# The second expert's rows of a token tile added by GpSimd, as a multiplication and an addition, in place of one VectorE instruction

## The chip, the cores and the metric

The kernel runs on one core of a Trainium2 chip. The metric is the time of one execution on the device, in microseconds (us). TensorE (PE), VectorE (DVE), ScalarE (ACT), GpSimd (POOL) and SyncE (SP) each serve a queue of their own in order; they wait for each other by semaphores.

## The reference, cut to what matters

Two layers work on 2048 tokens of 256 features. The part around the change is the mixture of experts of the first layer, and the layer norm of the next:

```python
topk_w, topk_idx = jax.lax.top_k(scores, K)                # K = 2 of 8 experts
topk_w = topk_w / (jnp.sum(topk_w, axis=-1, keepdims=True) + 1e-20)
...
y = jnp.einsum('te,teh->th', cw, expert_out)               # cw holds the two weights of a token
y = y + _swiglu_mlp(x, sw_gate, sw_up, sw_down)            # the shared expert
...
x = x + y
x = x + _L1_attn_ref(_layernorm(x, axis=-1), ...)          # a Mamba block: projection, convolution, scan
```

So each token's row of x gets two expert rows, each times its weight, and the row of the shared expert. Then come mean and variance of the row.

## The kernel before

The 2048 tokens are 16 tiles of 128 (`NT`), four tiles to a chunk (`TPC`), four chunks. `X` holds all rows in SBUF. The experts work on 39 slot tiles and store their output rows to `slots_out` in DRAM. Then GpSimd gathers, for each token tile t, the rows of its first and of its second expert with one indirect DMA each into `got[t % 4]`: there are four such buffers (they lie in `xs`, which is not yet in use, so the trace calls them xs). `combine(dve, t, k)` adds row k times its weight `gates[:, k, t]` to `X[:, t, :]` with one instruction of VectorE.

Chunk 0 (tiles 0 to 3) is combined inside the loop of the shared expert, `shared` on VectorE, at n == 8: first k = 0 of the four tiles, then k = 1. At n == 9 its moments follow (`norm_moments`, L1515 and on). Chunks 1 to 3 are combined inside `mamba_dve`: while the convolution of chunk c runs, three taps for each of six feature tiles, `next_norm` puts a piece of the preparation of chunk c + 1 behind every tap. Piece i adds k = 0 of the chunk's tile i, k = 1 of tile i - 1, and takes the moments of tile i - 2, for which it waits for `s_comb`, the count of second additions. In the rows below, the stage from 275 to 301 us is that of chunk 1's combining, the one from 301 to 325 chunk 2's, the one from 325 to 350 chunk 3's. Afterwards the same pieces normalise the rows (`xhat`, L1538); TensorE transposes them (L1848), ScalarE and VectorE split them in a high and a low part (`xTh`, `xTl`), and the next chunk's projections can start. The order on every engine is the order in which the code is written.

GpSimd's loop over tiles is short. Its only wait is for a free buffer:

```python
for t in range(NT):
    need(pool, s_comb, t - 3)
    for k in range(TOPK):
        g.indirect_dma_start(got[t % 4][:, k, :], None, ys_dram, ...).then_inc(s_got[t % 4], 16)
```

Of the kernel before, what the change touches and what calls it, by code (L numbers as in the profile page):

```python
# [5 lines left out]
ALU = mybir.AluOpType  # L6
# [12 lines left out]
NT = TOKENS // P  # L19
# [29 lines left out]
def build_program(nc, x, consts, wq, bq, wkv, bkv, gate_t, w_gu_t, w_down_t, sw_gu_t, sw_down_t, w_in, conv_w,  # L49
# [4 lines left out]
    with ExitStack() as ctx:  # L54
        def sem(name):
            return ctx.enter_context(nc.semaphore(name))

        def sb(name, shape, dt=F32, where=ctx):
            return where.enter_context(nc.sbuf_tensor(name, shape, dt))
# [6 lines left out]
        X = sb("X", [P, NT, DM])  # L66
# [10 lines left out]
        gates = sb("gates", [P, TOPK, NT])  # L77
# [119 lines left out]
        with ExitStack() as r:  # L197
# [5 lines left out]
            got = [xs[:, NT - 2 * TPC + i].rearrange("p (k a) d -> p k (a d)", k=TOPK) for i in range(4)]  # L203
# [72 lines left out]
        s_dn, s_yo = sem("expert_down"), sem("expert_rows")  # L276
        s_yst = [sem(f"rows_stored{i}") for i in range(2)]
        s_got = [sem(f"rows_gathered{i}") for i in range(4)]
        s_comb1, s_comb = sem("first_expert_added"), sem("second_expert_added")
        s_cload = sem("mamba_vectors_loaded")  # L280
        s_xbc, s_xin, s_halo, s_saved = sem("xbc_in_psum"), sem("xbc_copied"), sem("halo_placed"), sem("halo_saved")
# [49 lines left out]
        def place(eng, i):  # L331
            _, low, dram = placed[i]
            eng.dma_start(low.bitcast(F32), dram).then_inc(s_pld[i], 16)
# [26 lines left out]
        def stage_weights(eng, n):  # L360
            if n >= 2:
                wait_split(eng, n - 2)
            for _, _, dram, part in loads[n]:
                eng.dma_start(part, dram).then_inc(s_wld[n % 2], 16)
# [4 lines left out]
        def need(eng, semaphore, value):  # L369

            if not isinstance(value, int) or value > 0:
                eng.wait_ge(semaphore, value)
# [14 lines left out]
        def split_low(eng, builder, n):  # L387
            wait_staged(eng, n)
            eng.wait_ge(s_whi, n + 1)
            for high, low, _, part in loads[n]:  # L390
                last = builder.tensor_tensor(low, part, high.bitcast(F32), ALU.subtract)
            last.then_inc(s_wolo if n == W_OUT else s_wlo, 1)

        def bc(ap, shape):
            return ap.broadcast_to(shape)
# [351 lines left out]
        def mamba_pool(pool):  # L747
            g = nc.gpsimd
            pool.wait_ge(s_z, NT)
            pool.wait_ge(s_xbc, CONV_TILES * NC)  # L750
            pool.wait_ge(s_segc, 5)
            for b in range(NB):
                if b:
                    pool.wait_ge(s_segc, 5 + 3 * b)
                g.tensor_copy(RH[b][:], bc(head_of[:].rearrange("p (h o) -> p h o", o=1), [P, NH, P])).then_inc(s_segc, 1)
                g.memset(LH[b][:], 0.0).then_inc(s_segc, 1)
                pool.wait_ge(s_segc, 5 + 3 * b + 2)
                g.memset(LH[b][FLAT], 1.0).then_inc(s_segc, 1)
            pool.wait_ge(s_segc, 5 + 3 * NB)
            scan_loop(pool, ((0, pool_x), (1, pool_rows)))  # L760
# [26 lines left out]
        def pool_rows(pool, j, b):  # L787
# [8 lines left out]
                g.tensor_tensor(Sd[b][:], S[b][:], per_head(ex3[:, 2, one, :]), ALU.mult).then_inc(s_Sd, 1)  # L796
            g.tensor_tensor(xD[b][:], x_rows, bc(head_row[:, 1, :].rearrange("p (h o) -> p h o", o=1), rows), ALU.mult).then_inc(s_xD, 1)

        def combine(dve, t, k):
            rows = X[:, t, :]  # L800
            if k == 0:
                dve.wait_ge(s_sadd, t + 1)
                dve.wait_ge(s_got[t % 4], 16 * TOPK * (t // 4 + 1))
            else:
                dve.wait_ge(s_comb1, t + 1)
            nc.vector.scalar_tensor_tensor(rows, got[t % 4][:, k, :], gates[:, k, t:t + 1], rows,  # L806
                                           ALU.mult, ALU.add).then_inc((s_comb1, s_comb)[k], 1)
# [381 lines left out]
        def attention_of(c):  # L1189

            kv4 = kvc[c][:].rearrange("p t (g two d) -> p (t g) two d", two=2, d=HD)
            return [att[c % 2][:, i, :] for i in range(6)], [bc(kv4[:, :, i:i + 1, :], heads) for i in range(2)]
# [58 lines left out]
        @block.gpsimd  # L1251
        def _(pool):
            g = nc.gpsimd
            g.memset(ones[:], 1.0).then_inc(s_set, 1)
            g.iota(rank_w[:], pattern=[[-1, E]], base=E, channel_multiplier=0,
                   allow_small_or_imprecise_dtypes=True).then_inc(s_set, 1)
            g.iota(thresholds[:], pattern=[[P, NT]], base=0, channel_multiplier=0,
                   allow_small_or_imprecise_dtypes=True).then_inc(s_set, 1)
            g.iota(tile_no[:], pattern=[[1, SLOT_TILES]], base=0, channel_multiplier=0,
                   allow_small_or_imprecise_dtypes=True).then_inc(s_set, 1)  # L1260
            g.iota(lane_no[:], pattern=[[1, P]], base=0, channel_multiplier=0,
                   allow_small_or_imprecise_dtypes=True)
            g.iota(own_lane[:], pattern=[[0, 1]], base=0, channel_multiplier=1,
                   allow_small_or_imprecise_dtypes=True)
            g.iota(chunk_no[:], pattern=[[1, NT]], base=0, channel_multiplier=0,
                   allow_small_or_imprecise_dtypes=True)
            g.iota(tile_base[:], pattern=[[P, SLOT_TILES]], base=0, channel_multiplier=0,
                   allow_small_or_imprecise_dtypes=True).then_inc(s_set, 1)
            g.memset(picked[:, NT, :], 0.0).then_inc(s_set, 1)
            for i in range(2):  # L1270
                g.memset(eg[i][:, F:], 0.0).then_inc(s_set, 1)
            def attended(c):
                (_, _, _, _, _, weight), (_, value) = attention_of(c)
                pool.wait_ge(s_att, 3 * (c + 1))
                pool.wait_ge(s_prod, c + 1)
                spread = bc(weight.rearrange("p (n h o) -> p n h o", h=HPG, o=1), heads)
                g.tensor_tensor(heads_of(prod[c][:]), spread, value, ALU.mult).then_inc(s_value, 1)
                pool.wait_ge(s_value, c + 1)
                rows = X[:, c * TPC:(c + 1) * TPC, :]
                g.tensor_tensor(rows, rows, prod[c][:], ALU.add).then_inc(s_x1, 1)  # L1280

            split_low(pool, g, 0)
            split_low(pool, g, 1)
            attended(0)
            split_low(pool, g, 2)
            attended(1)
            attended(2)
            split_low(pool, g, 3)
            attended(3)
            if upto < 2:  # L1290
                return

            pool.wait_ge(s_segc, 1)
            g.tensor_copy(no_b[:, 0:P], ident)
            g.tensor_tensor(head_of[:], ident[:, 0:NH], ident[:, NH:2 * NH], ALU.add).then_inc(s_segc, 1)
            pool.wait_ge(s_segc, 2)
            g.tensor_tensor(head_of[:], head_of[:], ident[:, 2 * NH:3 * NH], ALU.add).then_inc(s_segc, 1)
            pool.wait_ge(s_segc, 3)
            g.tensor_scalar(head_of[:], head_of[:], -1.0, None, ALU.mult).then_inc(s_segc, 1)
            g.tensor_scalar(no_b[:, P:], after, -1e30, None, ALU.mult).then_inc(s_segc, 1)  # L1300
            pool.wait_ge(s_row, 1)
            pool.wait_ge(s_xst, 16 * NC)
            for j in range(SLOT_TILES):
                need(pool, s_gxT, j - 3)
                g.indirect_dma_start(gx[j % 4][:], None, xn_dram,  # L1305
                                     bass.IndirectOffsetOnAxis(row_i[:, j:j + 1], 0)).then_inc(s_gx[j % 4], 16)

            for i in range(2):
                pool.wait_ge(s_yst[i], 16 * len(range(i, SLOT_TILES, 2)))
            for t in range(NT):  # L1310
                need(pool, s_comb, t - 3)
                for k in range(TOPK):
                    g.indirect_dma_start(got[t % 4][:, k, :], None, ys_dram,  # L1313
                                         bass.IndirectOffsetOnAxis(slot_i[:, k, t:t + 1], 0)).then_inc(s_got[t % 4], 16)
            if upto < 3:
                return
            mamba_pool(pool)
# [759 lines left out]
```

## Time and profile before

| | us |
|---|---|
| median of 3 runs (lowest, highest) | 649.34 (648.82, 650.04) |
| the profiled execution's own time | 648.12 |
| its span, first to last instruction | 646.3 |
| busy PE, DVE, ACT, POOL in the span | 551.0, 428.4, 302.2, 177.6 |

The durations below come from the one profiled execution. Its span is 1.8 us shorter than its time, which holds the start and the end of the program too. A share of busy time is a mean over the whole span; what an instruction is worth is read from its own stage.

### The profile page before, as it was taken

What the parts mean: (1) busy time and instruction counts of PE and PEld (TensorE: products, weight loads), DVE (VectorE), ACT (ScalarE), POOL (GpSimd) and SP (SyncE); (2) the same over time, 40 slices, a digit from 0 to 9 for tenths busy, and PEclk for the clock granted to TensorE, in tenths of its full rate; (3) what the DMA queues carried; (4) which work ended last, traced back from release to release, by engine and by line L of the source; (5) the groups of instructions that cost most, each with busy time, mean ns of one, the idle gap of its engine ahead of it and who ended that gap; (6) DMA issues with size and microseconds to landing.
All of it is one profiled execution on the core that took longest, in us unless ns stands there. A gap on an engine that the chain in (4) does not pass through costs nothing.

```text
span 646.3 us, 9714 instructions
## 1 busy us (share of the span) xinstructions
PE 551.0 (85%) x3109; PEld 451.5 (70%) x3110; DVE 428.4 (66%) x911; ACT 302.2 (47%) x645; POOL 177.6 (27%) x171
## 2 busy tenths in 40 slices
PE   1941775799999999889889769999988989999997
PEld 1840455688878787668677536777767757989897
DVE  5989988644343356497985939888886885455331
ACT  2572341354444442468777844554546535152320
POOL 0157212433232053151400158667610000000000
PEclk9985786999798999789899969999989999999999
DMA  8200700233232251120100000000050000000101
GB/s 298 107 23 32 189 1 17 82 110 96 76 109 73 66 181 41 33 65 10 58 0 2 1 10 3 3 2 2 2 197 1 1 0 1 18 16 2 33 1 65
DMA packets 24260, 32.73 MB, mean 51 GB/s; under 512 B 4912, under 2 KB 19728, under 8 KB 24224
## 3 DMA queue, kind: packets, MB, share of 16 engines
q1 hardware_dynamic: 15200, 17.84, 8.7%
q0 software_dynamic: 3408, 9.31, 5.1%
q10 hardware_dynamic: 5616, 5.11, 2.3%
q8 instruction: 20, 0.33, 0.2%
q14 instruction: 16, 0.13, 0.1%
HBM read 22.85 MB, written 9.40 MB: 50 GB/s over the span
## 4 chain that ended last, share of the span: by engine, by line
PE 62%; DVE 25%; ACT 6%; issue 5%; DMA 1%; SPq 1%; ACTq 0%; DVEq 0%
PE bank L399 16%; PE bank L401 14%; PE bank L400 14%; PE bank L550 4%; DVE cv L829 3%; DVE xhat L1538 2%; PE bank L1962 2%; PE bank L560 2%; PE bank L1848 2%; DVE xs L829 2%; DVE stats L1515 2%; PE bank L565 2%; PE bank L1977 1%; DVE X L806 1%; PE bank L541 1%
## 5 line engine op out<-in xcount | busy, mean ns | idle before, releaser
L1305 POOL DMA_INDIRECT gx<-normed_rows,row_i x39 | 38.8, 994 | 87.0 <-PE bank L1962 61.1
L1848 PE MATMUL bank<-K,xhat 128*128 128x128 f32 x128 | 25.1, 329 | 42.7 <-DVE xhat L1538 42.7
L1313 POOL DMA_INDIRECT xs<-slots_out,slot_i x32 | 35.8, 1119 | 70.9 <-DVE X L806 41.1
L399 PE MATMUL bank<-xTh,w1h 128*128 128x512 f32 x128 | 52.7, 412 | 0.8 <-DVE xTl L1560 0.8
L1848 PEld LDWEIGHTS bank<-K,xhat 128*128 128x128 f32 x128 | 17.5, 160 | 49.5 <-issue 40.1
L400 PE MATMUL bank<-xTl,w1h 128*128 128x512 f32 x128 | 50.1, 392 | 0.0
L401 PE MATMUL bank<-xTh,w1l 128*128 128x512 f32 x128 | 50.1, 391 | 0.0
L1120 DVE TENSOR_TENSOR stage<-stage,bank 128x512 f32<-128x512 f32 x32 | 22.0, 687 | 40.9 <-ACT stage L1077 40.7
L1077 ACT ACTIVATE stage<-bank 128x512 f32<-128x512 f32 x32 | 19.1, 598 | 63.0 <-PE bank L401 62.9
L829 DVE SCALAR_TENSOR_TENSOR cv<-xin,cw,cv 128x512 f32<-128x512 f32 x51 | 37.7, 744 | 8.6 <-ACT cv L613 8.4
L550 PEld LDWEIGHTS bank<-xdt,Mt 128*128 128x128 f32 x256 | 33.5, 205 | 7.3 <-issue 5.2
L1795 DVE TENSOR_TENSOR gxl<-bank,gxh 128x256 fp32r<-128x256 f32 x39 | 16.5, 424 | 32.9 <-ACT gxh L1451 32.9
L399 PE MATMUL bank<-w2h,hh 128*128 128x256 f32 x128 | 36.5, 285 | 0.7 <-DVE w2l L1116 0.7
L550 PE MATMUL bank<-xdt,Mt 128*128 128x64 f32 x256 | 33.0, 286 | 4.1 <-DVE ya L994 4.1
L401 PE MATMUL bank<-w2h,hl 128*128 128x256 f32 x128 | 36.2, 283 | 0.0
L400 PE MATMUL bank<-w2l,hh 128*128 128x256 f32 x128 | 36.2, 283 | 0.0
L399 PE MATMUL bank<-guh,gxh 128*128 x78 | 29.7, 381 | 6.7 <-DVE gxl L1795 6.7
L1801 DVE TENSOR_TENSOR eg<-e_act,bank 128x176 f32<-128x176 f32 x39 | 13.2, 337 | 27.8 <-ACT e_act L1456 27.8
L975 DVE TENSOR_TENSOR Mt<-Em,bank 128x1024 f32<-128x1024 f32 x16 | 19.5, 1220 | 18.1 <-PE bank L556 12.0
L399 PEld LDWEIGHTS bank<-xTh,w1h 128*128 128x128 f32 x128 | 24.3, 190 | 7.8 <-DVE stage L1120 1.3
L1346 ACT ACTIVATE xTh<-bank 128x512 fp32r<-128x512 f32 x32 | 17.8, 598 | 25.2 <-PE bank L1848 25.2
L1538 DVE TENSOR_SCALAR xhat<-X,mv,rstd 128x256 f32<-128x256 f32 x64 | 28.8, 510 | 0.5
(307 smaller groups left out, 1797.4 us busy)
## 6 DMA issues: line engine op xcount, KB each, us to landing
slots_out<-yo ACTq DMA_DIRECT2D x39, 128.0 KB, 1.7
gul<-in_w_gu_t SPq DMA_DIRECT2D x4, 704.0 KB, 9.1
X<-in_x SPq DMA_DIRECT2D x4, 512.0 KB, 6.9
normed_rows<-xhat SPq DMA_DIRECT2D x4, 512.0 KB, 3.7
w_raw<-in_w_t SPq DMA_DIRECT2D x4, 512.0 KB, 5.7
out<-X SPq DMA_DIRECT2D x4, 512.0 KB, 2.9
stage<-in_w_in SPq DMA_DIRECT2D x2, 644.0 KB, 5.1
d1l<-in_w_down_t SPq DMA_DIRECT2D x2, 512.0 KB, 5.8
```

What stands on the lines that cost most here:

```text
L399: nc.tensor.matmul(o, ah, bh, start=first, stop=False)
L400: nc.tensor.matmul(o, ah, bl, start=False, stop=False)
L401: return nc.tensor.matmul(o, al, bh, start=False, stop=last)
L550: last = nc.tensor.matmul(banks[3][:, h * HP:(h + 1) * HP], Mt[b][:, h, :], xdt[b][:, h, :], start=True, stop=True)
L829: v.scalar_tensor_tensor(cv[slot(n)][:], xin[slot(n)][:, k:k + CH], cw[:, m, k:k + 1], cv[slot(n)][:], ALU.mult, ALU.add).then_inc(s_conv, 1)
L975: nc.vector.tensor_tensor(Mt[b][:], Em[:], bc(banks[0][:, 0:P].rearrange("p (o l) -> p o l", o=1), [P, NH, P]), ALU.mult).then_inc(s_Mt, 1)
L1077: a(h_act[n % 3][:], banks[n % 2][:], ACT.Silu).then_inc(s_hact, 1)
L1120: v.tensor_tensor(h_act[n % 3][:], h_act[n % 3][:], banks[2 + n % 2][:], ALU.mult).then_inc(s_hm, 1)
L1305: g.indirect_dma_start(gx[j % 4][:], None, xn_dram, bass.IndirectOffsetOnAxis(row_i[:, j:j + 1], 0)).then_inc(s_gx[j % 4], 16)
L1313: g.indirect_dma_start(got[t % 4][:, k, :], None, ys_dram, bass.IndirectOffsetOnAxis(slot_i[:, k, t:t + 1], 0)).then_inc(s_got[t % 4], 16)
L1538: nc.vector.tensor_scalar(xhat[:, t, :], X[:, t, :], mv[:, t, 0:1], rstd[:, t:t + 1], ALU.subtract, ALU.mult).then_inc(s_xhat, 1)
L1848: last = nc.tensor.transpose(norm_bank(n, k)[:, i * P:(i + 1) * P], xhat[:, c * TPC + i, k * P:(k + 1) * P], ident)
```

## The change

`combine` returns at once for k == 1, so VectorE does only the first addition. A new function on GpSimd does the second, in two instructions: the gathered rows times their weight in place, then the sum into `X`. GpSimd calls it for tile t - 3 ahead of the gathers of tile t, and for the last three tiles after the loop.

```diff
+        s_scaled = sem("second_rows_scaled")
...
+        def combine_second(pool, t):
+            pool.wait_ge(s_comb1, t + 1)
+            g, part = nc.gpsimd, got[t % 4][:, 1, :]
+            g.tensor_scalar(part, part, gates[:, 1, t:t + 1], None, ALU.mult).then_inc(s_scaled, 1)
+            pool.wait_ge(s_scaled, t + 1)
+            g.tensor_tensor(X[:, t, :], X[:, t, :], part, ALU.add).then_inc(s_comb, 1)
+
         def combine(dve, t, k):
+            if k == 1:
+                return
...
             for t in range(NT):
+                if t >= 3:
+                    combine_second(pool, t - 3)
                 need(pool, s_comb, t - 3)
                 for k in range(TOPK):
                     g.indirect_dma_start(got[t % 4][:, k, :], None, ys_dram,
                                          bass.IndirectOffsetOnAxis(slot_i[:, k, t:t + 1], 0)).then_inc(s_got[t % 4], 16)
+            for t in range(NT - 3, NT):
+                combine_second(pool, t)
```

The order of GpSimd's instructions, from the last gathers for the experts on (gx) to the first ones for the combining (xs, two to a tile), before:

```order
L1305 DMA gx<-normed_rows,row_i 128x256 [waits slot_xT] x35
L1313 DMA xs<-slots_out,slot_i 128x256 [waits rows_stored1,rows_stored0]
L1313 DMA xs<-slots_out,slot_i 128x256 x7
L1313 DMA xs<-slots_out,slot_i 128x256 [waits second_expert_added]
L1313 DMA xs<-slots_out,slot_i 128x256
```

The same place in the changed kernel, whose line numbers are higher by up to 14 (`first_expert_added` is `s_comb1`, `second_expert_added` is `s_comb`):

```order
L1315 DMA gx<-normed_rows,row_i 128x256 [waits slot_xT] x35
L1325 DMA xs<-slots_out,slot_i 128x256 [waits rows_stored1,rows_stored0]
L1325 DMA xs<-slots_out,slot_i 128x256 x5
L803 TENSOR_SCALAR xs<-xs,gates 128x256 [waits first_expert_added]
L805 TENSOR_TENSOR X<-X,xs 128x256 [waits second_rows_scaled]
L1325 DMA xs<-slots_out,slot_i 128x256 x2
```

Eight gathers (tiles 0 to 3) went out without a wait for the combining; now six do, and tile 3's two stand behind the pair of tile 0. From there on a pair and the two gathers of a tile take turns.

VectorE's order where chunk 2 is combined, beside the first feature tiles' taps (`cv`, L829 before), before:

```order
L806 SCALAR_TENSOR_TENSOR X<-xs,gates,X 128x256 [waits rows_gathered1,shared_added]
L806 SCALAR_TENSOR_TENSOR X<-xs,gates,X 128x256 [waits first_expert_added]
L829 SCALAR_TENSOR_TENSOR cv<-xin,cw,cv 128x512 [waits conv_step]
L806 SCALAR_TENSOR_TENSOR X<-xs,gates,X 128x256 [waits rows_gathered2,shared_added]
L806 SCALAR_TENSOR_TENSOR X<-xs,gates,X 128x256 [waits first_expert_added]
L1515 BN_STATS stats<-X 128x6 [waits second_expert_added]
L829 SCALAR_TENSOR_TENSOR cv<-xin,cw,cv 128x512 [waits halo_placed,xbc_copied]
L820 COPY xs<-halo 128x3 [waits halo_saved,conv_step]
L806 SCALAR_TENSOR_TENSOR X<-xs,gates,X 128x256 [waits rows_gathered3,shared_added]
L806 SCALAR_TENSOR_TENSOR X<-xs,gates,X 128x256 [waits first_expert_added]
L1515 BN_STATS stats<-X 128x6 [waits second_expert_added]
```

And in the changed kernel:

```order
L816 SCALAR_TENSOR_TENSOR X<-xs,gates,X 128x256 [waits rows_gathered1,shared_added]
L839 SCALAR_TENSOR_TENSOR cv<-xin,cw,cv 128x512 [waits conv_step]
L816 SCALAR_TENSOR_TENSOR X<-xs,gates,X 128x256 [waits rows_gathered2,shared_added]
L1529 BN_STATS stats<-X 128x6 [waits second_expert_added]
L839 SCALAR_TENSOR_TENSOR cv<-xin,cw,cv 128x512 [waits halo_placed,xbc_copied]
L830 COPY xs<-halo 128x3 [waits halo_saved,conv_step]
L816 SCALAR_TENSOR_TENSOR X<-xs,gates,X 128x256 [waits rows_gathered3,shared_added]
L1529 BN_STATS stats<-X 128x6 [waits second_expert_added]
```

The instructions that waited for `first_expert_added` are gone from VectorE; the moments stand where they stood, and `second_expert_added`, which VectorE used to raise itself, is now raised by GpSimd.

## Rows read from the trace of the kernel before

**Rows 1.** Page: busy us of each engine, share of the span, instructions.
```profile
PE 551.0 (85%) x3109; PEld 451.5 (70%) x3110; DVE 428.4 (66%) x911; ACT 302.2 (47%) x645; POOL 177.6 (27%) x171
```

**Rows 2.** Chain of waits, 225 to 350 us, by line: share of the stretch.
```profile
by line: PE bank L399 14.1%; issue 12.2%; PE bank L400 11.8%; PE bank L401 11.7%; DVE cv L829 11.0%; DVE xs L829 7.5%; DVE X L806 7.0%; DVE stats L1515 3.4%; DVE xTl L1560 3.1%; DVE xhat L1538 2.0%; DVE s_act L1692 1.9%; ACT cv L613 1.9%; A
```

**Rows 3.** Busy time by stretch: length, PE, PEld, DVE, ACT, POOL, granted clock, DMA.
```profile
225.00:266.00 41.00, 36.98 (x192) 29.47 (x192) 25.21 (x52) 16.73 (x26) 17.27 (x16) 0.98 0.33 103
266.00:275.00 9.00, 8.49 (x43) 7.68 (x43) 2.00 (x7) 1.27 (x2) 0.00 (x0) 0.69 0.00 0
301.00:325.00 24.00, 22.35 (x115) 17.77 (x115) 20.74 (x56) 18.99 (x34) 9.77 (x8) 0.93 0.15 44
```

**Rows 4.** Line L806: duration ns min/median/max, first and last start.
```profile
L806 DVE SCALAR_TENSOR_TENSOR X<-xs,gates,X x32: 472/479/482, 249.2 to 331.7; 128x256 f32<-128x256 f32 x32
```

**Rows 5.** Timeline of VectorE, chunk 0: start us, us, engine, line.
```profile
249.17 3.25 DVE L806 SCALAR_TENSOR_TENSOR X<-xs,gates,X 128x256 f32<-128x256 f32 x8
...
253.54 1.39 DVE L1515 BATCH_NORM_STATS2 stats<-X 128x6 f32<-128x256 f32 x4
```

**Rows 6.** Timeline of GpSimd: last gather of tile 11, then tiles 12 and 13.
```profile
287.81 1.36 POOL L1313 DMA_INDIRECT xs<-slots_out,slot_i  x1 [0.30 <-issue]
304.18 1.21 POOL L1313 DMA_INDIRECT xs<-slots_out,slot_i  x1 [15.02 <-DVE X L806]
...
308.72 0.95 POOL L1313 DMA_INDIRECT xs<-slots_out,slot_i  x1 [0.30 <-issue]
```

**Rows 7.** Line L1313: duration ns min/median/max; time to landing.
```profile
L1313 POOL DMA_INDIRECT xs<-slots_out,slot_i x32: 942/947/1742, 231.2 to 315.1; - x32
...
DMA to landing us min/median/max: 2.7/3.0/4.8
```

**Rows 8.** GpSimd's groups by form: busy us, mean ns, idle before us.
```profile
L1280 POOL TENSOR_TENSOR X<-X,prod 128x1024 f32<-128x1024 f32 x4 | 9.4, 2346 | 0.3
...
L391 POOL TENSOR_TENSOR sdl<-stage,sdh 96x256 fp32r<-96x256 f32 x1 | 0.8, 766 | 0.0
...
L1300 POOL TENSOR_SCALAR K<-K 128x128 bf16<-128x128 f32 x1 | 0.5, 529 | 0.1
...
L1299 POOL TENSOR_SCALAR head_of<-head_of 128x8 f32<-128x8 f32 x1 | 0.2, 245 | 0.1
```

**Rows 9.** Lines L1005 and L797 of the scan: duration ns min/median/max.
```profile
L1005 DVE TENSOR_TENSOR yg<-ya,zs x16: 691/1298/1417, 389.9 to 488.3; 128x512 f32<-128x512 f32 x16
...
L797 POOL TENSOR_TENSOR xD<-xs,head_row x16: 1041/1489/1549, 379.2 to 472.1; 128x512 f32<-128x512 f32 x16
```

**Rows 10.** Timeline of TensorE, from the shared expert to the first convolution matmul.
```profile
256.39 0.39 PE L399 MATMUL bank<-sdh,shh 128*128 128x256 f32 x1 [0.33 <-DVE X L1702]
...
261.18 0.40 PE L401 MATMUL bank<-xTh,sgul 128*96 128x512 f32 x1
261.85 1.73 PE L1848 MATMUL bank<-K,xhat 128*128 128x128 f32 x8 [0.27 <-DVE xhat L1538]
265.61 0.76 PE L399 MATMUL bank<-xTh,wih 128*128 128x512 f32 x1 [2.03 <-DVE xTl L1560]
```

**Rows 11.** Timeline of VectorE, chunk 1: first addition, w_out's split, last moments.
```profile
275.44 0.48 DVE L806 SCALAR_TENSOR_TENSOR X<-xs,gates,X 128x256 f32<-128x256 f32 x1
...
280.43 1.30 DVE L391 TENSOR_TENSOR wol<-stage,woh 128x1024 fp32r<-128x1024 f32 x1 [1.19 <-ACT woh L384]
...
285.62 0.42 DVE L1515 BATCH_NORM_STATS2 stats<-X 128x6 f32<-128x256 f32 x1
```

**Rows 12.** Timeline of VectorE, chunks 2 and 3: first addition, last moments.
```profile
301.91 0.48 DVE L806 SCALAR_TENSOR_TENSOR X<-xs,gates,X 128x256 f32<-128x256 f32 x1
...
309.57 0.42 DVE L1515 BATCH_NORM_STATS2 stats<-X 128x6 f32<-128x256 f32 x1
...
325.47 0.48 DVE L806 SCALAR_TENSOR_TENSOR X<-xs,gates,X 128x256 f32<-128x256 f32 x1
...
333.08 0.42 DVE L1515 BATCH_NORM_STATS2 stats<-X 128x6 f32<-128x256 f32 x1
```

## The prediction

> **What bounds the kernel now.** I read the page first: the matrix engine and VectorE carry the most work and GpSimd the least [rows 1], so giving GpSimd work looks cheap. But the change touches one stretch only, from 249 to 333 us, and there the share of the whole span says little. The chain of waits, cut to 225 to 350 us, runs through matmuls and VectorE in turn, and the combining additions themselves (L806) are 7.0% of it [rows 2]. The busy times by stage say the same: in chunk 2's stage VectorE works 20.74 of 24 us and the matrix engine 22.35, while GpSimd works 9.77 [rows 3]. So both of the first two are nearly full, and a stall of VectorE there is paid.
>
> VectorE's additions come to 32, each 0.48 us long [rows 4], and eight in a row take 3.25 us [rows 5], which is 0.41 us a piece. They wait for nothing. That is because GpSimd has gathered each chunk's rows a whole chunk ahead: the gathers of tiles 8 to 11 were issued before 290 us, and the next ones begin at 304.18 us, as soon as chunk 2's first tile has been combined and its buffer is free [rows 6]. There are four buffers and four tiles in a chunk, so the reach ahead is exactly one chunk. The reader is to see that VectorE never looks at GpSimd's pace in this kernel.
>
> **What the change does to it.** Sixteen additions leave VectorE: 16 x 0.41 = 6.5 us of its time. They become 16 pairs on GpSimd, a multiplication and an addition. More important is where they stand. GpSimd serves its queue in order, and the pair of tile t-3 now stands ahead of the gathers of tile t. Two new waits follow. Tile 3 of each chunk cannot be gathered until the first tile of the *same* chunk has had both additions, so the reach ahead shrinks from four tiles to three. And the second addition of a chunk's second, third and fourth tile stands behind the two gather issues of the next buffer, which VectorE used not to wait for at all. VectorE's moments (L1515) wait for the second addition; behind them in VectorE's queue stand the convolution taps, and behind these everything else.
>
> The prices. One gather issue takes 0.95 us and 0.30 us before it, and the last of a tile's two lands 3.0 us after it began [rows 6, 7]. So a tile's two cost 2.5 us of GpSimd and land 0.30 + 1.25 + 3.0 = 4.55 us after GpSimd turns to them. (Upper bound for the two 2.8 us, since single issues took up to 1.74 us.)
>
> The pair: neither instruction is in this trace at 128 x 256. For the addition, 96 x 256 took 0.77 us and 128 x 1024 took 2.35 us, a quarter of which is 0.59; I take 0.68 between them. For the multiplication by a column of scalars, 128 x 128 took 0.53 us and 128 x 8 took 0.245; the line through them gives 0.83 us at 256 columns; the lower bound is half of a 1.04 us instruction of 512 columns, 0.52 [rows 8, 9]. I take 0.68. The addition waits for the multiplication; dependent GpSimd instructions stood 0.07 to 0.1 us apart [rows 8]. The pair is thus 1.2 to 1.7 us; I take s = 1.5 us where VectorE mostly stands still. In the convolution stages I take s = 1.7 us, since some of it collides with VectorE: when the gate (L1005, 0.69 us undisturbed) met GpSimd's xD product (1.04 us undisturbed), they took 1.42 and 1.49 us [rows 9]. That is 0.45 us on the GpSimd instruction, so 0.9 us on a pair at worst (s = 2.6).
>
> The Trainium skill ("SBUF — State Buffer", section "Who interferes with whom") says that a VectorE instruction with two SBUF inputs and a GpSimd instruction that reads SBUF exclude each other for a whole instruction. The rows of L1005 and L797 agree. By that rule every tap, whose tile and accumulator both lie in SBUF, could block and be blocked by the pair; what comes of it is the third rival.
>
> Now the four places, each on the times of before.
>
> *Chunk 0*, in the shared expert's stage. The first addition ends at 249.17 + 0.41 = 249.6 us [rows 5]. GpSimd's pair ends at 251.1, tile 3's gathers land at 255.65, and VectorE's first addition of tile 3 ends at 256.1 (all eight were over at 252.4). GpSimd goes on: three times two issues and a pair, 3 x 4.0 = 12 us, so the fourth second addition ends at 263.1 and the moments start at 263.2 instead of 253.54 us: **+9.7 us**. This is on the path: transposes at 261.85 followed VectorE's rows at once, and the first convolution matmul at 265.61 waited for their low part [rows 10]. Bounds by s alone: 8.4 to 10.5.
>
> *Chunk 1*: the first addition ends at 275.85; the pair and 3 x (2.5 + 1.7) give 275.85 + 1.7 + 12.6 = 290.15 us for the last second addition. VectorE took the last moments at 285.62 us [rows 11]: **+4.6 us**. The 1.2 us that VectorE stood before L391 (for w_out) is eaten inside this figure.
>
> *Chunk 2*: 302.3 + 1.7 + 12.6 = 316.6 against 309.57 us [rows 12]: **+7.1 us**.
>
> *Chunk 3*: only tile 15 is left to gather. 325.87 + 1.7 + 2.5 + 3 x 1.7 = 335.2 against 333.08 us [rows 12]: **+2.2 us**. The landing (332.1) is earlier and does not decide.
>
> The 6.5 us saved on VectorE is inside these sums: it only brings VectorE earlier to a wait, so it is worth nothing there.
>
> Clock: with 2.03 us idle ahead of it, the matrix engine's stretch from 266 to 275 us was granted 0.69 of its clock, between the two levels of 1.2 and 2.4 GHz; the stretch before it 0.98 [rows 3, 10]. In the changed kernel it will stand some 6 us before the last two tiles of the shared expert's down projection and the last up projection, which took 256.4 to 261.4 = 5.0 us. At 0.69 they take 5.0 x (0.98/0.69) = 7.1: **+2.1 us** (0 if the clock holds, about 4 if it is at half nearly throughout).
>
> Sum: 9.7 + 4.6 + 7.1 + 2.2 + 2.1 = 25.7 us. On the profiled execution's 648.12 us (span 646.3; 1.2 us under the median of 649.34) that is **674 us**. With s = 1.2 throughout and no clock loss the four are 8.4, 2.6, 5.1 and 0.2 = 16.3, so 664; with s = 2.6 in the convolution stages, 1.7 in chunk 0, 2.8 us for a gather pair and 4 us of clock they are 11.4, 9.1, 11.6, 6.1 and 4, so 690, all ends at once.
>
> **Rivals.**
> 1. *GpSimd keeps up and the freed VectorE time shows* (the other sign). Then 6.5 us are gained: 641.6 us. It holds where a chunk's chain on GpSimd is shorter than VectorE's own way from the first tile's addition to the last moments: 9.8 us in chunk 1, 7.3 us in chunk 2. The three gather pairs alone are 7.5 us and s comes four times, so s would have to be under 0.6 us for chunk 1 and below nothing for chunk 2. Chance 0.03; no change (gains and stalls cancelling) 0.02.
> 2. *Chunk 0 pays, the convolution stages largely don't*, because the matrix engine or ScalarE paces them and VectorE catches up: 648.1 + 9.7 + 2.1 = 660 us, with a few us of the rest. For it speaks the matrix engine's 93% in chunk 2's stage [rows 3]; against it, that VectorE has only 24 - 20.74 = 3.3 us of idle time in a chunk to catch up in, and that the matrix engine waits for the taps in turn. Chance 0.13.
> 3. *Collisions at every instruction*: each of the 24 GpSimd instructions of the convolution stages is held 0.45 us: 12 pairs x 0.9 = 10.8 us, of which 12 x 0.2 = 2.4 is in the sum: 682 us, and more if VectorE's taps are held as well. Against it: in those stages VectorE mostly stands waiting, and an engine that stands cannot collide. Chance 0.10.
>
> **How the numbers follow.** The forecast as worked out, 664 to 682 us, has 0.72. The predicted time is its middle sum, 674. The range runs from 662, which takes in the better part of rival 2, to 686, which takes in rival 3 and not all upper ends at once. Within 0.2% is about what three timed runs can tell from no change; only rival 1 and its neighbour lie there or beyond: faster 0.03, same 0.02, slower 0.95.
>
> **What would show it.** In the changed kernel's profile: the fourth tile's first addition waits for a gather in each chunk; the moments (L1515 before) wait for GpSimd's addition, in total near 20 us; GpSimd alternates pairs and issues without idling for the length of a chain of 12 to 13 us in chunks 0 to 2; the multiplication and the addition measure 0.5 to 0.85 and 0.6 to 0.8 us; the matrix engine stands some 6 us in the down projection of chunk 2 of the shared expert and starts again at a lower clock. Stretches before 249 and after 370 us keep their lengths. The prediction is wrong if VectorE does not wait for GpSimd in the convolution stages, if the pair costs under 1.2 or over 2 us, or if another engine makes up the delay.

## The result, and the profile after

The changed kernel takes 681.99 us (median of 4 runs, 681.27 to 683.57) against 649.69 us before in the same session. The ratio is 1.0496, with a 95% interval of 1.0466 to 1.0526: 32.2 us slower (30.3 to 34.2). The profiled execution has a span of 680.0 us, 33.7 us over the one before.

The waits of VectorE from 225 to 410 us come first (who waited for whom, us in total, times, longest):

```profile
DVE stats L1529 <- POOL X L805: 19.2, 6, 6.9
DVE X L816 <- DMA xs<-slots_out,slot_i: 12.0, 3, 5.9
```

Neither wait existed before. Together they are 31.2 us, close to the loss of 32.2 us. The first is the moments waiting for GpSimd's addition, the second the fourth tile's first addition waiting for its gather.

How the chain on GpSimd looks in chunk 0 is in its timeline (start us, us, line, operation, idle before it and what ended that):

```profile
249.59 1.48 POOL L803 TENSOR_SCALAR xs<-xs,gates 128x256 f32<-128x256 f32 x1 [10.57 <-DVE X L816]
251.16 0.73 POOL L805 TENSOR_TENSOR X<-X,xs 128x256 f32<-128x256 f32 x1
252.04 1.02 POOL L1325 DMA_INDIRECT xs<-slots_out,slot_i  x1 [0.15 <-issue]
253.37 0.96 POOL L1325 DMA_INDIRECT xs<-slots_out,slot_i  x1 [0.30 <-issue]
254.37 0.94 POOL L803 TENSOR_SCALAR xs<-xs,gates 128x256 f32<-128x256 f32 x1
255.40 0.72 POOL L805 TENSOR_TENSOR X<-X,xs 128x256 f32<-128x256 f32 x1
...
264.04 0.72 POOL L805 TENSOR_TENSOR X<-X,xs 128x256 f32<-128x256 f32 x1
```

From 249.59 us on GpSimd has no pause longer than an issue's own 0.3 us until the fourth pair ends at 264.76. It is busy, not waiting; that is a chain of 15.2 us. VectorE stands beside it, in the same stretch:

```profile
249.01 1.27 DVE L816 SCALAR_TENSOR_TENSOR X<-xs,gates,X 128x256 f32<-128x256 f32 x3
256.19 0.54 DVE L816 SCALAR_TENSOR_TENSOR X<-xs,gates,X 128x256 f32<-128x256 f32 x1 [5.91 <-DMA xs<-slots_out,slot_i]
...
264.79 1.41 DVE L1529 BATCH_NORM_STATS2 stats<-X 128x6 f32<-128x256 f32 x4 [6.87 <-POOL X L805]
```

Before, the eight additions and the moments followed each other without a gap [rows 5]; the moments came at 253.54 us, now at 264.79. In chunk 2's stage the same pattern stands between the convolution's taps:

```profile
320.86 0.48 DVE L816 SCALAR_TENSOR_TENSOR X<-xs,gates,X 128x256 f32<-128x256 f32 x1
...
328.29 0.48 DVE L816 SCALAR_TENSOR_TENSOR X<-xs,gates,X 128x256 f32<-128x256 f32 x1 [3.03 <-DMA xs<-slots_out,slot_i]
...
332.41 0.43 DVE L1529 BATCH_NORM_STATS2 stats<-X 128x6 f32<-128x256 f32 x1 [2.57 <-POOL X L805]
...
336.63 0.43 DVE L1529 BATCH_NORM_STATS2 stats<-X 128x6 f32<-128x256 f32 x1 [3.14 <-POOL X L805]
```

First addition to last moments is 336.63 - 320.86 = 15.8 us, where it was 7.7 [rows 12]. The prices of the new instructions, over all sixteen (ns, min/median/max):

```profile
L803 POOL TENSOR_SCALAR xs<-xs,gates x16: 924/950/1721, 249.6 to 361.9; 128x256 f32<-128x256 f32 x16
...
L805 POOL TENSOR_TENSOR X<-X,xs x16: 722/732/1006, 251.2 to 363.3; 128x256 f32<-128x256 f32 x16
```

And VectorE's sixteen remaining additions, whose longest was 482 ns before [rows 4]:

```profile
L816 DVE SCALAR_TENSOR_TENSOR X<-xs,gates,X x16: 474/566/975, 249.0 to 360.3; 128x256 f32<-128x256 f32 x16
```

The matrix engine shows the stall at the shared expert, and what it does to the clock. Its two starts in the down projection of chunk 2:

```profile
257.98 0.58 PE L400 MATMUL bank<-sdh,shh 128*128 128x256 f32 x1 [5.28 <-DVE shl L1711]
...
267.65 0.58 PE L400 MATMUL bank<-sdh,shh 128*128 128x256 f32 x1 [5.84 <-DVE X L1716]
```

It stood 5.28 and 5.84 us. The eighteen matmuls behind the second stall, those of the last two tiles, took 3.85 us at a granted clock of 0.50, the lower of its two levels (1.2 GHz). Before, the same eighteen, from 256.39 us on, took 2.21 us at 1.00, the upper level (2.4 GHz). First the changed kernel's stretch, then the one before (columns as in [rows 3]):

```profile
267.65:271.50 3.85, 3.85 (x18) 3.85 (x19) 0.71 (x2) 0.00 (x0) 0.00 (x0) 0.50 0.13 38
```
```profile
256.39:258.60 2.21, 2.21 (x18) 2.21 (x19) 0.70 (x2) 0.00 (x0) 1.60 (x3) 1.00 0.42 122
```

### The profile page after: what moved, and what is told of

It reads as the page before. It is cut to its first block and busy times, and to the rows that moved or that the text cites. A ratio compares the mean times of both kernels' runs of the same rounds, so it can differ in the third digit from the quotient of the medians.

```text
span 680.0 us, 9722 instructions
## 1 busy us (share of the span) xinstructions
PE 554.5 (82%) x3101; PEld 456.6 (67%) x3110; DVE 427.1 (63%) x895; ACT 302.2 (44%) x645; POOL 204.6 (30%) x203
## 5 line engine op out<-in xcount | busy, mean ns | idle before, releaser
L400 PE MATMUL bank<-wih,xTh 128*128 128x8 f32 (+1 forms) x64 | 23.3, 364 | 26.9 <-DVE dts L868 24.0
L1325 POOL DMA_INDIRECT xs<-slots_out,slot_i x32 | 33.1, 1034 | 29.2 <-DMA slots_out<-yo 21.7
L1529 DVE BATCH_NORM_STATS2 stats<-X 128x6 f32<-128x256 f32 x64 | 23.2, 413 | 23.7 <-POOL X L805 19.2
L1809 DVE TENSOR_TENSOR gxl<-bank,gxh 128x256 fp32r<-128x256 f32 x39 | 16.5, 424 | 33.0 <-ACT gxh L1465 33.0
L803 POOL TENSOR_SCALAR xs<-xs,gates 128x256 f32<-128x256 f32 x16 | 18.1, 1131 | 60.6 <-DVE X L816 60.3
L551 PE MATMUL bank<-xdt,Mt 128*128 128x64 f32 x256 | 32.2, 281 | 4.1 <-DVE ya L1004 4.1
L400 PEld LDWEIGHTS bank<-wih,xTh 128*128 128x128 f32 x64 | 12.9, 201 | 30.5 <-DVE dts L868 25.5
L985 DVE TENSOR_TENSOR Mt<-Em,bank 128x1024 f32<-128x1024 f32 x16 | 19.5, 1220 | 19.1 <-PE bank L557 12.7
```

What stands on the lines that cost most here:

```text
L400: nc.tensor.matmul(o, ah, bh, start=first, stop=False)
L551: last = nc.tensor.matmul(banks[3][:, h * HP:(h + 1) * HP], Mt[b][:, h, :], xdt[b][:, h, :], start=True, stop=True)
L985: nc.vector.tensor_tensor(Mt[b][:], Em[:], bc(banks[0][:, 0:P].rearrange("p (o l) -> p o l", o=1), [P, NH, P]), ALU.mult).then_inc(s_Mt, 1)
L1325: g.indirect_dma_start(got[t % 4][:, k, :], None, ys_dram, bass.IndirectOffsetOnAxis(slot_i[:, k, t:t + 1], 0)).then_inc(s_got[t % 4], 16)
L1529: nc.vector.bn_stats(stats[:, t, :], X[:, t, :]).then_inc(s_stats, 1)
```

## The experiments

Three theories were put against each other. **Q**, the queue: in each chunk the pairs and the gather issues take turns on GpSimd, and VectorE waits for the end of that chain. **R**, the reach: gathers reach three tiles ahead, no longer four, and the late fourth tile is the loss. **A**, arithmetic: GpSimd is slow at it and collides with VectorE wherever the pairs stand.

Each experiment gives a ratio to the kernel before, from 4 runs, or 12 in the third, fourth and last. The kernel before ran again beside each of them, with medians of 650.6 to 651.8 us, and the ratio is taken to those runs. The table also gives what the traces show chunk by chunk: us from the start of the chunk's first addition to the start of its last moments (in chunk 0, which takes its moments together, of their first). It leaves out all that happens elsewhere, such as the clock of other stages, and so compares closely.

| kernel | chunk 0 | 1 | 2 | 3 | sum over before | by the ratio |
|---|---|---|---|---|---|---|
| before | 4.4 | 10.2 | 7.7 | 7.6 | | |
| changed | 15.8 | 16.5 | 15.8 | 11.2 | +29.4 | +32.2 |
| only the wait | 8.5 | 10.1 | 9.4 | 8.7 | +6.7 | +6.7 |
| reach of four | 16.5 | 17.1 | 16.1 | 8.5 | +28.5 | +31.4 |
| pairs first | 8.6 | 10.3 | 8.7 | 8.6 | +6.4 | +6.1 |
| pairs first, chunk 0 on VectorE | 4.4 | 10.3 | 8.7 | 8.6 | +2.0 | +0.7 |
| addition only | 11.9 | 12.2 | 13.0 | 9.0 | +16.2 | +17.8 |
| chunk 0 on VectorE | 4.4 | 16.5 | 16.0 | 11.2 | +18.3 | +19.5 |
| two-tensor multiplication | 14.1 | 15.7 | 15.5 | 10.6 | +26.2 | +29.7 |
| the same, pairs first, chunk 0 on VectorE | 4.4 | 10.5 | 9.2 | 8.7 | +3.0 | +2.7 |

**Only the wait.** VectorE does all additions, as before; the gathers wait like the changed kernel's.

```diff
             for t in range(NT):
+                need(pool, s_comb1, t - 2)
                 need(pool, s_comb, t - 3)
```

> VectorE does both additions, as before the change; only GpSimd's gathers of tile t wait, in addition, for the first addition of tile t-3, as they do in the changed kernel. Theory Q (the queue: in each chunk a chain on GpSimd of four pairs and three times two gather issues in turn, and VectorE's moments wait for its end): the chain is gone, only tile 3's gather is late: +3.8 us in chunk 0, about 0.5 each in chunks 2 and 3, so 654 us (652 to 656). Theory R (the reach: the gathers of each chunk's fourth tile come too late, and that is most of the 32 us): over 670 us. Theory A (arithmetic: GpSimd is slow at it and collides with VectorE, wherever the pairs stand): 650 us.

Measured: 659.16 us, ratio 1.0103 (1.0041 to 1.0165), 6.7 us. VectorE's timeline in chunk 0:

```profile
252.07 1.27 DVE L806 SCALAR_TENSOR_TENSOR X<-xs,gates,X 128x256 f32<-128x256 f32 x3
257.34 2.07 DVE L806 SCALAR_TENSOR_TENSOR X<-xs,gates,X 128x256 f32<-128x256 f32 x5 [4.01 <-DMA xs<-slots_out,slot_i]
```

Chunk 0 lost the 4 us that were worked out; chunks 2 and 3 lost 1.7 and 1.0, not 0.5 each, so the time lies above the 652 to 656 us that Q gave, and above A's 650. R, which wanted over 670 us, falls. The lost reach alone is a fifth of the loss.

**Reach of four.** The pair of tile t - 4 ahead of the gathers of tile t.

```diff
-                if t >= 3:
-                    combine_second(pool, t - 3)
+                if t >= 4:
+                    combine_second(pool, t - 4)
...
-            for t in range(NT - 3, NT):
+            for t in range(NT - 4, NT):
```

> The changed kernel with the pair of tile t-4 (not t-3) ahead of the gathers of tile t, and the last four after the loop: the gathers reach four tiles ahead again, and no first addition waits for a gather. Theory Q: in chunks 0 to 2 the chain is as long as it was, only chunk 3 loses its gathers from it: 678 us (676 to 681). Theory R: the loss is mostly gone, 650 to 658 us. Theory A: 682 us.

Measured: 681.98 us, ratio 1.0482 (1.0432 to 1.0532). R wanted 650 to 658 and is out. The total is within the error of the changed kernel's, so A's 682 us fits it, and Q's 676 to 681 only just misses; it does not decide between those two. The traces show 0.9 us less than in the changed kernel. VectorE's waits for gathers are gone, and the same time stands in the waits for the addition:

```profile
DVE stats L1529 <- POOL X L805: 30.3, 8, 13.6
```

30.3 us where it was 19.2 + 12.0. The end of the chain counts; which link VectorE meets on the way does not. Chunk 3, which has no gathers left in its chain, fell from 11.2 to 8.5 us, as Q has it; chunks 0 to 2 gave most of it back. In chunk 0 the first pair meets more of VectorE's work and takes 2.9 us (247.17 to 250.06) in place of 2.3. And in all three the first issue of a round now takes the buffer that the addition just ahead of it frees, and starts 0.27 us behind that addition in place of 0.15.

**Pairs first.** The four pairs of a chunk in a row, its eight gathers for the next chunk behind them.

```diff
             for t in range(NT):
-                if t >= 3:
-                    combine_second(pool, t - 3)
+                if t and t % TPC == 0:
+                    for i in range(t - TPC, t):
+                        combine_second(pool, i)
...
-            for t in range(NT - 3, NT):
+            for t in range(NT - TPC, NT):
```

> The changed kernel with the four pairs of a chunk in a row on GpSimd and the eight gathers for the next chunk behind them. Theory Q: the chain of a chunk is 2.4 + 3 x 1.75 = 7.7 us in place of about 15. Chunk 0 ends at 257.3 against 253.5 us (+3.8 us and about 1 of clock); in chunks 1 to 3 it ends about when VectorE comes to the moments, up to 1.5 us gained in each: 652 us (648 to 656). Theory R: 650 to 653 us, since the gathers are early. Theory A: the 16 pairs and their collisions stay, over 670 us.

Measured: 657.5 us, ratio 1.0093 (1.0059 to 1.0128), 6.1 us over before. Chunk 0 on GpSimd, then VectorE's moments:

```profile
253.16 1.88 POOL L803 TENSOR_SCALAR xs<-xs,gates 128x256 f32<-128x256 f32 x1 [7.81 <-DVE X L816]
...
260.46 0.72 POOL L805 TENSOR_TENSOR X<-X,xs 128x256 f32<-128x256 f32 x1
261.33 1.02 POOL L1326 DMA_INDIRECT xs<-slots_out,slot_i  x1 [0.15 <-POOL X L805]
```
```profile
261.21 1.41 DVE L1530 BATCH_NORM_STATS2 stats<-X 128x6 f32<-128x256 f32 x4 [5.77 <-POOL X L805]
```

The chain is 8.0 us long (253.16 to 261.18), where it was 15.2. All sixteen pairs are still on GpSimd, and four fifths of the loss are gone, by order alone. A, which wanted over 670, falls as the main cause. Q was 4 us too hopeful: chunk 0 costs what was worked out, but chunks 1 to 3 gained nothing.

**Pairs first, chunk 0 on VectorE.** The order is that of the run before it. `combine` leaves out k == 1 only from tile 4 on, and `combine_second` does nothing for tiles 0 to 3, whose second additions VectorE keeps.

> As the one before, but chunk 0's second additions stay on VectorE (12 pairs on GpSimd). Theory Q: no chain in chunk 0, and in chunks 1 to 3 up to 1.5 us gained in each, less what VectorE loses to collisions: 647 us (644 to 650). Theory R: the same. Theory A: three quarters of the loss stay, over 665 us.

Measured: 651.86 us, ratio 1.0010 (0.9976 to 1.0043). No loss is left that can be measured, but no gain either, though VectorE was relieved of 12 additions, 12 x 0.41 = 4.9 us. Where they went is in chunk 2 of its trace, GpSimd first:

```profile
303.48 1.00 POOL L807 TENSOR_TENSOR X<-X,xs 128x256 f32<-128x256 f32 x1
304.46 1.09 POOL L805 TENSOR_SCALAR xs<-xs,gates 128x256 f32<-128x256 f32 x1
305.64 0.79 POOL L807 TENSOR_TENSOR X<-X,xs 128x256 f32<-128x256 f32 x1
...
307.58 0.74 POOL L807 TENSOR_TENSOR X<-X,xs 128x256 f32<-128x256 f32 x1
```
```profile
303.81 0.96 DVE L818 SCALAR_TENSOR_TENSOR X<-xs,gates,X 128x256 f32<-128x256 f32 x1
...
307.62 0.72 DVE L917 COPY halo<-xin 128x3 f32<-128x3 f32 x1
...
310.09 0.43 DVE L1532 BATCH_NORM_STATS2 stats<-X 128x6 f32<-128x256 f32 x1 [0.65 <-POOL X L807]
```

VectorE's addition that met GpSimd's addition took 0.96 us, twice its 0.48; a copy of three columns that takes 0.16 us took 0.72 beside another one. Added up over chunks 1 to 3, from the first addition to the last moments, VectorE's instructions took 4.9 us longer than their usual lengths (0.3 us in the kernel before): as much as the 4.9 us saved. It also waited 1.3 us for the pairs. So theory A is right in this: a pair that runs beside working taps costs VectorE about what it saves. In the changed kernel the same sum is 3.4 us, but there the chain on GpSimd ends last.

**Addition only.** Leaves out the multiplication: the second expert's rows are added without their weight.

```diff
-            g.tensor_scalar(part, part, gates[:, 1, t:t + 1], None, ALU.mult).then_inc(s_scaled, 1)
-            pool.wait_ge(s_scaled, t + 1)
```

> The changed kernel without GpSimd's multiplication: the second expert's rows are added without their weight, one instruction in place of two. Theory Q: the multiplication (0.95 us and 0.08 behind it, more for the first one of a chunk) leaves the chain four times in each of chunks 0 to 2 and about three times in chunk 3: 682 - 15 x 1.1 = 666 us (663 to 670). Theory R: only the first pair of a chunk counts, 4 x 1.5 = 6 us: 676 us. Theory A: half of GpSimd's arithmetic is gone, so half of the 32 us: 666 us as well.

Measured: 667.38 us, ratio 1.0273 (1.0216 to 1.0331). The multiplications are worth 14 to 15 us, as their 15 places in the chain say; R's 676 is out again. It does not tell Q from A.

**Chunk 0 on VectorE**, else the changed kernel's order.

> The changed kernel's order, but chunk 0's second additions stay on VectorE. By the traces chunk 0 costs 11.4 us to its moments, 1.7 us at a lower clock of TensorE behind them, and gives 1.2 us back before chunk 1. Theory Q: 682 - 12 = 670 us (668 to 672). Theory A: a quarter of 32 us less: 674 us.

Measured: 670.12 us, ratio 1.0299 (1.0234 to 1.0364). Chunk 0 alone makes 12 us of the loss, as worked out from the traces; the other chunks keep theirs (16.5, 16.0, 11.2 us), so the four losses add up.

**Two-tensor multiplication.** The weight broadcast along the row, in place of a column of scalars.

```diff
-            g.tensor_scalar(part, part, gates[:, 1, t:t + 1], None, ALU.mult).then_inc(s_scaled, 1)
+            g.tensor_tensor(part, part, bc(gates[:, 1, t:t + 1], [P, DM]), ALU.mult).then_inc(s_scaled, 1)
```

> The changed kernel, but GpSimd multiplies with the two-tensor instruction, the weight broadcast along the row, in place of the one that takes a column of scalars. In the changed kernel's trace the latter took 0.95 us undisturbed, and the two-tensor addition of the same shape 0.73. Theory Q with this price as the term that was mis-sized: the instruction takes 0.73 us, and the chain gets 0.22 us shorter some 15 times: 682 - 3.3 = 678.5 us. If the 0.95 us come from the place or from collisions and not from the kind of instruction: 682 us.

Measured: 678.71 us, ratio 1.0457 (1.0361 to 1.0552). Its interval holds the changed kernel's ratio, so the total alone settles little; the trace does (ns, min/median/max):

```profile
L803 POOL TENSOR_TENSOR xs<-xs,gates x16: 615/628/1559, 249.0 to 358.4; 128x256 f32<-128x256 f32 x16
```

628 against 950 ns for the same product: the kind of instruction sets the price. The four chunks got 3.3 us shorter together.

**The kernel before once more**, for a second trace.

> The kernel before once more, for a second trace of it. In its first trace the scan (first to last mixing matrix) took 96.6 us at a granted clock of 0.96; in all traces of changed kernels so far 98.2 to 99.4 us at 0.93 to 0.94, though none of them touches the scan. If that is a matter of the execution, this trace may show either; if the changes lengthen the scan, it shows 96.6 again.

Measured: 650.8 us. The mixing matrices of the scan, duration and first and last start, in this trace:

```profile
L975 DVE TENSOR_TENSOR Mt<-Em,bank x16: 1207/1222/1222, 382.5 to 481.1; 128x1024 f32<-128x1024 f32 x16
```

98.6 us; the granted clock from 377 to 482 us was 0.94, and 0.96 in the first trace (375 to 478 us), where the scan took 96.6. So the scan's two lengths are a matter of the execution, and the 2.2 us by which it was longer in the changed kernel's trace (413.6 to 512.4 us) need not be the change's.

**The best pieces together.** Pairs first, chunk 0 on VectorE, and the two-tensor multiplication.

> Chunk 0 on VectorE, the four pairs of a chunk in a row ahead of its gathers, and the multiplication as a two-tensor instruction (0.63 us in place of 0.95). In the run without the last step the moments of chunks 1 to 3 came 0.1 to 1.0 us later than before the change, VectorE waited 1.3 us for the pairs and its remaining additions took 0.72 us in place of 0.48. Theory Q: the waiting goes and each chunk ends up to 1 us earlier: 649 us against 650.7 of before (647.5 to 651). Theory C (collisions with GpSimd's reads cost VectorE what it was relieved of): 651 us, no gain that can be measured.

Measured: 654.26 us, ratio 1.0042 (1.0012 to 1.0072), slower than before. VectorE waits only 0.6 us in all for the pairs, and still each of chunks 1 to 3 takes 0.3 to 1.5 us longer than before. Q's 647.5 to 651 is out, and the time lies even above C's 651. The quicker pairs collide more than the others did: VectorE's instructions in chunks 1 to 3 took 7.4 us longer than usual, and the multiplication itself 1.06 us (median of twelve) where it took 0.63 in the run with the changed kernel's order. None of the versions that were run with pairs on GpSimd beat the kernel before.

## Why the prediction was right, and where it was short

The time lies in the range of 662 to 686 us; the point, 674, was 8 us short of 682. Going by its steps:

- *A gather of the fourth tile and the moments will wait for GpSimd.* The moments waited in every chunk, 19.2 us in all ("near 20" was forecast). The fourth tile waited for its gather in three of the four, 12.0 us in all; in chunk 1, where VectorE had stood 1.35 us for `w_out` and came to it only at 294.52 us, it did not, and there that step missed.
- *The chain: a pair, then three times two issues and a pair.* The order was right, the length too small: GpSimd's chain lasted 15.2, 15.9 and 15.2 us in chunks 0 to 2, where the prediction's signs named 12 to 13 and its own sum gives 13.5 in chunk 0. Chunk 0 took 15.8 us from the first addition to the moments, where 14.0 were worked out (263.2 - 249.2). That the order is the cause is shown: with the pairs ahead of the gathers the loss falls from 32 to 6 us.
- *The price of a pair, 1.5 and 1.7 us.* This is the term that failed. A pair measured 1.75 us from the start of the multiplication to the end of the addition (254.37 to 256.12). The addition was sized well (0.73 us, 0.68 assumed); the multiplication took 0.95 us and 0.68 was assumed; even the line through [rows 8] gave only 0.83, as upper bound, and the signs 0.5 to 0.85. And the collisions were not spread thinly: most fell on the first pair of a chunk, when VectorE was still working. That pair took 2.3 us in chunk 0 (249.59 to 251.89) and 2.4 to 2.5 us at the start of the others, where 1.5 and 1.7 were assumed, and "over 2 us" was a sign of being wrong. Chunk 1's second pair (2.5 us) and chunk 3's last (2.2) were held as well.
- By place, measured against predicted (traces, before to after): chunk 0 +11.4 for 9.7; chunk 1 +6.3 for 4.6; chunk 2 +8.1 for 7.1; chunk 3 +3.6 for 2.2. Together 29.4 for 23.6.
- *The clock, +2.1 us.* The way from the moments to the first convolution matmul grew from 265.61 - 253.54 = 12.1 to 278.56 - 264.79 = 13.8 us: +1.7, of which the eighteen matmuls shown above make 1.6. The last up projection, which the estimate put at 0.69 of the clock too, ran at 1.00. And 1.2 us were given back: from the first convolution matmul to chunk 1's first addition took 9.8 us before and 8.6 after. Before, that stretch began with 5.9 us at a granted clock of 0.50, now with 2.9 us. The return was not foreseen, nor was the first of the two stalls.
- Of the 33.7 us between the two spans, 29.4 + 1.7 - 1.2 = 29.9 are accounted for by these places. Some 3 us lie between the chunks and in the last convolution chunk; 2.2 us are the scan of one execution, of which the following stages returned 1.4. The cause of the 3 us was not separated. So the miss of 8.0 us is 5.8 us in the four places and 3.8 us that no step named, less 1.6 us that the clock cost under its estimate; that the last two partly cancel is luck.
- *Rival 1, the freed VectorE time shows:* did not come, and not even where the chain was removed. The reason in the prediction (the chain is too long) was only half of it; the collisions take the rest.
- *Rival 2, the convolution stages hide their part:* false; they made 18 of the 29 us.
- *Rival 3, collisions at every instruction:* false for this order, in which most of the multiplications took their undisturbed 0.95 us. It is what decides once the order is mended.

The Trainium skill ("SBUF — State Buffer", section "Who interferes with whom") has a VectorE instruction with two SBUF inputs and a GpSimd instruction that reads SBUF shut each other out. The trace agrees beside GpSimd's addition, where 0.48 us became 0.96 us, and GpSimd's multiplication of 0.95 us became up to 1.72. For a whole instruction, as the prediction has it, the trace does not bear it out beside the multiplication by a column: a VectorE addition from 354.03 us on took 0.63 us and ended inside the multiplication from 353.48 to 354.83 us.

## What to carry to other kernels

When work goes to an engine that looks idle, look at what its queue already holds and who waits for that: here the arithmetic stood between gathers, and a chunk's last result waited for six gather issues, four of which belonged to the next chunk. Put the work that somebody waits for ahead of the work that fetches for later; that alone returned four fifths of the loss. Then price the rest against what it does to the other engine's instructions: here twelve additions taken from VectorE saved it 4.9 us and lengthened its own instructions by as much.

## What the runs showed of the hardware that was not expected

- GpSimd took longer for a multiplication by a column of scalars (0.95 us at 128 x 256, fp32) than for adding two full tensors (0.73), and less for the same product with the column broadcast as a second tensor (0.63).
- Beside working VectorE taps the second form lost its lead: 1.06 us (median) where it took 0.63.
- VectorE's addition was held 0.48 us beside a GpSimd addition (0.96 us), and 0.15 us beside GpSimd's multiplication by a column (0.63 us).
- A VectorE copy of 128 x 3 elements took 0.72 us beside a GpSimd addition, 0.16 alone.
